# A Flamingo gated block on one core: waits by output half and part, bf16 rounding constants, and another order of the work

## The chip, the cores and the metric

The kernel runs on one core of a Trainium2 chip. The metric is the time of the program on the device in microseconds (us), the median of several runs; lower is better.

## What is computed

For 4 batches of 1024 tokens of width 1024 (32 tiles of 128 tokens), with `x` in float32:

```python
# attention over 64 learned sets per batch; only the sets named in itok may be chosen, the best two are mixed
q = layernorm(x) @ W_q.T + b_q
scores = (q @ desc_router.T) / 32, -inf where the set is not among the token's four
w = softmax over the two best sets
x = x + tanh(g_xattn) * (w @ ctx)
# a linear layer whose inputs went through float8 (e4m3) and back, per token and block of 128
xd = per_token_dequant(layernorm(x))        # q = fp8(v * 448 / amax), then q * amax / 448
wd = per_block_dequant(weight)              # one amax for each block of 128 x 128
out = (xd @ wd.T) as bfloat16
x = x + tanh(g_ffn) * out
```

## The kernel before

Five instruction streams are written out by hand, one for each engine, and they meet only at semaphores: SP starts transfers, POOL (GpSimd), ACT (ScalarE), PE (TensorE) and DVE (VectorE) compute. What a stream does, and when, is a list of calls of small functions: first a prologue, written call by call, then `slot(k, live)`, the work of one tile's pitch, run in a loop of four tiles and, at the end, for the slots in which fewer and fewer stages are live.

**The weights (prologue only).** The 1024 x 1024 weight is held as 8 row blocks. For each block `w` the chain is: `largest` (DVE) finds the largest value of each 128 columns; for a group of blocks (two, two and four blocks) `turn_maxima` and `spread_maxima` (PE) with `block_maxima` and `block_scales` (DVE) make one scale for each 128 x 128 block; `w_scale_up` (ACT) multiplies; then the value is rounded to the float8 grid: `w_magic` (DVE, two instructions: the AND keeps the exponent bits, the second multiplies and takes a maximum, which gives a constant), `w_add_magic` (POOL) adds the constant, and `w_rounded` (POOL, for block 5 DVE) takes it away again, result in bf16; `w_dequantise` (POOL for even blocks, ACT for odd ones) scales back. `w_high` (ACT) writes an fp16 copy, `w_low` (DVE) the fp16 rest, and SP turns both by DMA (`turn_w_high`, `turn_w_low`) into `wt`.

**The router (prologue only).** PE folds the router into W_q (`fold_part` 0 to 3), DVE takes its mean (`router_mean`), ACT and PE make `fold` (`fold_less_mean`, `turn_fold`, `fold_cols`).

**A tile.** `turn_x`, `scores`, `turn_scores` (PE, float32) with `x_cols` and `scores_rows` (ACT) give the scores; `x_stats`, `top_two`, `choice`, `softmax` (DVE) and `exp_second` (ACT) choose two sets; `turn_choice` and `mix_sets` (PE) and `add_sets` (DVE) add them. Then `centre`, `squares` (ACT), `tile_maxima`, `variance`, `tile_scales` (DVE), `rstd_x1` (POOL), `scale_tile` (ACT), `magic` (DVE), `add_magic` (POOL), `rounded` (DVE), `dequantise` (POOL) do to the tile what was done to the weights; `high` (ACT) and `low` (DVE) split it, SP turns it (`turn_high`, `turn_low`), and `layer(t, h, part)` multiplies: for each output half `h` (512 columns, one PSUM bank, `psF0` and `psF1`) three parts of 8 matmuls each, high x high, high x low, low x high. `layer_half` (ACT) copies a half out, `gated` (ACT) and `gated_sum` (POOL) finish the tile, SP stores it.

Before the change `layer` of the first tile waits, ahead of its first matmul, for all 16 turned pieces of the weights. One semaphore, `ffn_ready`, counts finished halves, and one, `ob_done`, counts copied halves, so the halves have to come in the order 0, 1. The constants `ec` are float32.

## Time and profile before

| | us |
|---|---|
| median of 3 runs (532.29 to 533.71) | 533.62 |
| the profiled execution, its own time | 532.08 |
| its span in the profile | 530.3 |
| PE busy | 472.1 |
| DVE busy | 413.4 |
| ACT busy | 346.0 |
| POOL busy | 302.4 |

The span is what the profile shows from the first to the last instruction; 1.78 us of the execution's own time lie outside it. Busy time of matmuls is modelled from their starts, so that a busy PE need not be one at its peak; the granted clock (PEclk) is that of TensorE, in tenths of full speed, in 40 equal slices of 13.26 us. A timeline row gives start, duration, engine, line, operation, the tile written and read with its shape, and in brackets how long the engine was idle ahead of it and who released it. Starts of neighbouring instructions on an engine can lie a little closer than the durations say, because the end of one overlaps the start of the next by some 0.07 to 0.1 us.

### The profile page before, as it was taken

How to read it: one execution, taken by the hardware profiler on the slowest of the kernel's cores; microseconds unless marked ns; L12 is line 12 of the kernel's file. 1: busy time of each engine (PE TensorE's matmuls, PEld its weight loads, DVE VectorE, ACT ScalarE, POOL GpSimd, SP SyncE). 2: the span in 40 equal slices, each digit the busy share in tenths (PEclk: the TensorE clock that was granted, in tenths of full speed). 3: DMA queues.
4: the chain of work that ended last, by engine and by line, in shares of the span. 5: the costliest groups of instructions: out<-in, count | busy, mean ns of one | idle time of the engine just before them, and what ended most of it. 6: DMA issues, size and time to landing. Idle time of an engine off the chain costs nothing.

```text
span 530.3 us, 8367 instructions
## 1 busy us (share of the span) xinstructions
PE 472.1 (89%) x2580; PEld 238.0 (45%) x2580; DVE 413.4 (78%) x930; ACT 346.0 (65%) x718; POOL 302.4 (57%) x196
## 2 busy tenths in 40 slices
PE   1855431999999999999999999999999999999986
PEld 1253311444555544555555545555544455544333
DVE  3699989788878778877887778788888778788731
ACT  1575973667777776677666677666666766666641
POOL 6577985455555555555555555555555555555541
PEclk9965755799999999999999999999999999999999
DMA  8962456435435444444334444444443344323332
GB/s 294 409 190 46 93 110 124 66 85 164 120 109 118 119 119 119 119 119 116 104 104 112 117 119 119 119 119 119 119 117 111 111 116 119 81 66 88 84 88 91
DMA packets 97782, 64.47 MB, mean 122 GB/s; under 512 B 86812, under 2 KB 86820, under 8 KB 97764
## 3 DMA queue, kind: packets, MB, share of 16 engines
q1 hardware_dynamic: 96624, 63.98, 44.3%
q10 hardware_dynamic: 1140, 0.28, 0.3%
q8 instruction: 8, 0.13, 0.1%
q14 instruction: 10, 0.08, 0.0%
HBM read 26.50 MB, written 16.78 MB: 82 GB/s over the span
## 4 chain that ended last, share of the span: by engine, by line
PE 74%; DVE 10%; POOL 8%; issue 3%; ACT 2%; DMA 2%; DVEq 0%; ACTq 0%; POOLq 0%
PE psF L955 56%; PE psM L937 6%; PE psG L908 5%; PE psX L897 4%; POOL w_rows L475 2%; DVE amax L1208 2%; DVE lo L1103 1%; POOL xv L527 1%; POOL qb L341 1%; DMA r_rows<-in_L_xattn_desc_router 1%; ACT xv L614 1%; POOL xv L533 1%; DVE ec L1223 1%; POOL w_rows L485 1%; DVE qb L1236 1%
## 5 line engine op out<-in xcount | busy, mean ns | idle before, releaser
L955 PE MATMUL psF<-wt,late 128*128 128x512 f16 x1536 | 348.1, 380 | 2.0 <-ACT ob L699 1.9
L955 PEld LDWEIGHTS psF<-wt,late 128*128 128x128 f16 x1536 | 145.9, 98 | 189.7 <-issue 29.3
L527 POOL TENSOR_TENSOR xv<-xv,ec 128x1024 f32<-128x1024 f32 x32 | 75.4, 2356 | 142.9 <-DVE ec L1226 142.9
L614 ACT ACTIVATE xv<-xv,up 128x128 f32<-128x128 f32 x256 | 78.2, 388 | 61.8 <-DVE up L1214 61.8
L533 POOL TENSOR_TENSOR xv<-qb,down 128x1024 f32<-128x1024 bf16 x32 | 61.6, 1925 | 51.9 <-DVE qb L1236 51.9
L1182 DVE SCALAR_TENSOR_TENSOR late<-psM,prob,xs 128x1024 f32<-128x1024 f32 x32 | 41.1, 1284 | 50.1 <-PE psM L937 50.0
L540 POOL TENSOR_TENSOR late<-late 128x1024 f32<-128x1024 f32 x31 | 73.0, 2354 | 3.8 <-ACT late L709 3.8
L693 ACT ACTIVATE hi<-xv 128x1024 f16<-128x1024 f32 x32 | 33.8, 1057 | 37.9 <-POOL xv L533 37.9
L699 ACT ACTIVATE ob<-psF,pow 128x512 bf16<-128x512 f32 x64 | 43.1, 680 | 20.6 <-PE psF L955 20.6
L672 ACT ACTIVATE xv<-late,negm 128x1024 f32<-128x1024 f32 x32 | 36.8, 1149 | 26.1 <-DVE negm L1187 26.1
L897 PE MATMUL psX<-ident,xs 128*128 128x128 f32 x256 | 36.9, 292 | 10.8 <-DMA xs<-in_x 9.4
L1236 DVE TENSOR_TENSOR qb<-xv,ec 128x1024 bf16<-128x1024 f32 x32 | 39.2, 1225 | 4.8 <-POOL xv L527 4.1
L1243 DVE TENSOR_TENSOR lo<-xv,hi 128x1024 f16<-128x1024 f32 x32 | 40.0, 1251 | 3.1 <-ACT hi L693 3.1
L937 PE MATMUL psM<-sets,mix 64*128 64x512 f32 x128 | 39.0, 688 | 2.5 <-ACT mix L658 2.5
L1128 DVE BATCH_NORM_STATS2 st<-xs 128x6 f32<-128x512 f32 x64 | 41.0, 682 | 0.0
L908 PE MATMUL psG<-xt,fold 128*64 128x128 f32 x512 | 38.5, 297 | 2.4 <-ACT xt L644 2.4
L897 PEld LDWEIGHTS psX<-ident,xs 128*128 128x128 f32 x256 | 32.5, 152 | 18.0 <-DMA xs<-in_x 11.3
L1200 DVE TENSOR_REDUCE acmax<-xv 128x8 f32<-128x1024 f32 x32 | 38.7, 1209 | 0.0
L908 PEld LDWEIGHTS psG<-xt,fold 128*64 128x64 f32 x512 | 30.2, 147 | 16.3 <-issue 13.7
L709 ACT ACTIVATE late<-ob,gates 128x1024 f32<-128x1024 bf16 x31 | 35.6, 1148 | 1.6
L678 ACT ACTIVATE squared<-xv 128x1024 bf16<-128x1024 f32 x32 | 33.8, 1056 | 1.0
L644 ACT ACTIVATE xt<-psX 128x1024 f32<-128x1024 f32 x32 | 32.1, 1004 | 0.0
(94 smaller groups left out, 477.7 us busy)
## 6 DMA issues: line engine op xcount, KB each, us to landing
xs<-in_x SPq DMA_DIRECT2D x32, 512.0 KB, 3.3
out_x<-late SPq DMA_DIRECT2D x31, 512.0 KB, 2.8
w_rows<-in_L_ffn_weight SPq DMA_DIRECT2D x8, 512.0 KB, 11.8
late<-in_L_xattn_W_q SPq DMA_DIRECT2D x4, 1024.0 KB, 13.1
sets<-in_ctx SPq DMA_DIRECT2D x2, 512.0 KB, 18.0
late<-hi SPq DMA_TRANSPOSE x32, 3.1
late<-lo SPq DMA_TRANSPOSE x32, 3.1
out_x<-late SPq DMA_DIRECT2D x2, 256.0 KB, 2.0
```

The source lines that it names most:

```text
L527: pool.tensor_tensor(xv[:, r, :], xv[:, r, :], ec[:, r, :].bitcast(F32), ALU.add).then_inc(t_done, 1)
L533: pool.tensor_tensor(blocks(xv[:, r, :]), blocks(qb[:, r, :]), wide(down[:, r, :]), ALU.mult).then_inc(xd_done, 1)
L540: pool.tensor_tensor(x1[:, t.place, :], x1[:, t.place, :], gy[:, t.place % R2, :], ALU.add).then_inc(fin_done, 1)
L614: ins = act.activation(dst[:, fs], src[:, fs], ACT.Copy, scale=cols[:, f:f + 1])
L699: act.activation(ob[:, r, h * HALF:(h + 1) * HALF], psF[h][:], ACT.Copy, scale=pow2[:, h:h + 1]).then_inc(ob_done, 1)
L897: mm = pe.transpose(psX[:, k, :], xs[:, t.place, k * P:(k + 1) * P], ident[:])
L908: mm = pe.matmul(ps_sct[odd * N:(odd + 1) * N, :], fold[:, f, :], xt[:, t.place % R2, f, :], start=(f < 2), stop=(f >= KB - 2))
L937: mm = pe.matmul(psM[:, h, :], mix[rows, r, :], sets[rows, t.place, :], start=True, stop=True)
L955: mm = pe.matmul(psF[h][:], rows[:, r, k, :], wt[:, w, k, h * HALF:(h + 1) * HALF], start=(part == 0 and k == 0), stop=(part == 2 and k == ...
L1128: dve.bn_stats(st1[:, r, h, :], xs[:, t.place, h * HALF:(h + 1) * HALF]).then_inc(bn1_done, 1)
L1182: dve.scalar_tensor_tensor(out=x1[:, t.place, :].rearrange("p (h c) -> p h c", h=NH), in0=psM[:], scalar=prob[:, r:r + 1], in1=xs[:, t.pla ...
L1236: dve.tensor_tensor(qb[:, r, :], xv[:, r, :], ec[:, r, :].bitcast(F32), ALU.subtract).then_inc(q_done, 1)
```

## The change

`ec` becomes a 16-bit tile. The AND reads only the upper 16 bits of each float32 (a step of two 16-bit elements) and writes uint16; the second instruction works on it as bf16; POOL's addition and the subtractions read one float32 and one bf16 operand. The first tile's `layer` waits, at each half and part, only for the weights that this half and part read. `ffn_ready` and `ob_done` become one semaphore for each half, so that the halves' parts may be interleaved. The order of calls is new in the prologue and in the slots of all five streams.

(The first `slot` in it is that of DVE, the second that of PE; `w_magic` changes as `magic` does; the lines from `w_high(7)` on are ACT's, ahead of the first layer.)

```diff
-        ec = sb("ec", [P, R2, D], I32)
+        ec = sb("ec", [P, R2, D], U16)
...
+        def upper(ap):
+            return ap.bitcast(U16).rearrange("p (c two) -> p c two", two=2)[:, :, 1]
...
             def magic(t):
...
-                dve.tensor_scalar(ec[:, r, :], xv[:, r, :].bitcast(I32), EXPONENT_BITS, None,
+                dve.tensor_scalar(ec[:, r, :], upper(xv[:, r, :]), EXPONENT_BITS >> 16, None,
                                   ALU.bitwise_and).then_inc(e_done, 1)
                 dve.wait_ge(e_done, count(t))
-                dve.tensor_scalar(ec[:, r, :].bitcast(F32), ec[:, r, :].bitcast(F32), ROUND_MUL, ROUND_MIN,
+                dve.tensor_scalar(ec[:, r, :].bitcast(BF16), ec[:, r, :].bitcast(BF16), ROUND_MUL, ROUND_MIN,
                                   ALU.mult, ALU.max).then_inc(c_done, 1)
...
-                pool.tensor_tensor(xv[:, r, :], xv[:, r, :], ec[:, r, :].bitcast(F32), ALU.add).then_inc(t_done, 1)
+                pool.tensor_tensor(xv[:, r, :], xv[:, r, :], ec[:, r, :].bitcast(BF16), ALU.add).then_inc(t_done, 1)
...
-                dve.tensor_tensor(qb[:, r, :], xv[:, r, :], ec[:, r, :].bitcast(F32), ALU.subtract).then_inc(q_done, 1)
+                dve.tensor_tensor(qb[:, r, :], xv[:, r, :], ec[:, r, :].bitcast(BF16), ALU.subtract).then_inc(q_done, 1)
...
             def layer(t, h, part):
                 r = t.place % R2
+                if t.static() and t.number() == 0 and part < 2:
+                    for odd in range(2):
+                        pe.wait_ge((w_ht_turned, w_lt_turned)[part][odd], 16 * (h + 1) * HB // 2)
                 if part == 0:
-                    if t.static() and t.number() == 0 and h == 0:
-                        for odd in range(2):
-                            pe.wait_ge(w_ht_turned[odd], 16 * OB // 2)
-                            pe.wait_ge(w_lt_turned[odd], 16 * OB // 2)
-                    if h == 0:
-                        pe.wait_ge(ht_turned[r], turns(t))
-                    wait_past(pe, ob_done, t.plus(-1), NH, h)
-                if h == 0 and part == 2:
+                    pe.wait_ge(ht_turned[r], turns(t))
+                    wait_past(pe, ob_done[h], t.plus(-1))
+                if part == 2:
                     pe.wait_ge(lt_turned[r], turns(t))
...
                 if part == 2:
-                    mm.then_inc(ffn_ready, 1)
+                    mm.then_inc(ffn_ready[h], 1)
...
             def slot(k, live):
+                if live(-1):
+                    add_sets(k.plus(-1))
+                if live(0):
+                    top_two(k)
...
             def slot(k, live):
...
                 if live(-2):
+                    layer(k.plus(-2), 0, 0)
+                    layer(k.plus(-2), 1, 0)
                     layer(k.plus(-2), 0, 1)
+                    layer(k.plus(-2), 1, 1)
                     layer(k.plus(-2), 0, 2)
...
             w_high(7)
+            scale_tile(first(1))
             high(first(0))
-            scale_tile(first(1))
+            x_cols(first(4))
             mix_cols(first(2))
```

The slot of DVE now reads, in order: `add_sets(k-1)`, `top_two(k)`, `tile_maxima(k-1)`, `variance(k-1)`, `tile_scales(k-1)`, `choice(k)`, `low(k-2)`, `magic(k-1)`, `softmax(k)`, `x_stats(k+1)`, `rounded(k-1)`: one tile goes from the sum to its rounding within one slot. Before, `tile_scales` of a tile and its `magic` stood in two successive slots. The slot of ACT begins `centre(k-1)`, `squares(k-1)`, `high(k-2)`, `x_cols(k+1)`, `exp_second(k)`, `scale_tile(k-1)`. The slot of POOL is `rstd_x1(k-1)`, `add_magic(k-1)`, `rstd_x(k+1)`, `dequantise(k-1)`, `gated_sum(k-3)`.

Three places of the order, of the program before and then of the changed one. The first is PE from the fold of the router to the scales of the third group of weight blocks. L884 (L889 in the changed file) is `fold_part`, L848 (L853) `router_bias`, L897 (L902) `turn_x`, L857 (L862) `turn_fold`, L868 (L873) `turn_maxima`, L874 (L879) `spread_maxima`, L908 (L913) `scores`, L918 (L923) `turn_scores`. Before:

```order
L884 MATMUL psF<-late,r_t 64x512 x8
L848 MATMUL psS<-r_t,bq_cols 128x64 x8
L897 MATMUL psX<-ident,xs 128x128 x8
L857 MATMUL psM<-pair,fold_rows 128x64 x8
L868 MATMUL psM<-ident,w_amax 32x128
L874 MATMUL psM<-blk_diag,ones 128x32
L897 MATMUL psX<-ident,xs 128x128 x8
L908 MATMUL psG<-xt,fold 64x128 x8
L918 MATMUL psS<-ident,sct 128x128
L926 MATMUL psM<-ident,chosen 128x128
L897 MATMUL psX<-ident,xs 128x128 x8
```

Changed:

```order
L889 MATMUL psF<-late,r_t 64x512 x8
L853 MATMUL psS<-r_t,bq_cols 128x64 x8
L889 MATMUL psF<-late,r_t 64x512 x8
L862 MATMUL psM<-pair,fold_rows 128x64 x8
L902 MATMUL psX<-ident,xs 128x128 x8
L913 MATMUL psG<-xt,fold 64x128 x8
L902 MATMUL psX<-ident,xs 128x128 x8
L923 MATMUL psS<-ident,sct 128x128
L873 MATMUL psM<-ident,w_amax 32x128
L913 MATMUL psG<-xt,fold 64x128 x8
L879 MATMUL psM<-blk_diag,ones 128x32
L923 MATMUL psS<-ident,sct 128x128
```

The bias of the router now stands between two pieces of the fold, and the third group's maxima are turned and spread only behind two tiles' transposes and the first tile's scores, where before they followed the fold directly.

The second place is DVE at the end of the weights: L1103 is `w_low`, L1128 to L1133 `x_stats`, L1140 to L1149 `top_two`, L1200 `tile_maxima`, L1194 `variance`, L1208 to L1214 `tile_scales`, L1223 and L1226 the two instructions of `magic`, L1236 `rounded`. Before, from the first tile's `magic` on:

```order
L1223 TENSOR_SCALAR ec<-xv 128x1024
L1226 TENSOR_SCALAR ec<-ec 128x1024
L1128 BN_STATS st<-xs 128x6 x2
L1130 BN_AGGR mv<-st 128x2
L1133 TENSOR_SCALAR ve<-mv 128x1
L1103 TENSOR_TENSOR lo<-w_rows,hi 128x1024
L1128 BN_STATS st<-xs 128x6 x2
L1130 BN_AGGR mv<-st 128x2
L1133 TENSOR_SCALAR ve<-mv 128x1
L1236 TENSOR_TENSOR qb<-xv,ec 128x1024
L1103 TENSOR_TENSOR lo<-w_rows,hi 128x1024
L1208 TENSOR_SCALAR amax<-acmax,rstd 128x8
```

Changed, up to the second tile's `tile_scales`:

```order
L1149 MAX_INDEX idx<-top,masked 128x8
L1223 TENSOR_SCALAR ec<-xv 128x1024
L1226 TENSOR_SCALAR ec<-ec 128x1024
L1200 TENSOR_REDUCE acmax<-xv 128x8
L1194 TENSOR_SCALAR ve<-sumsq 128x1
L1103 TENSOR_TENSOR lo<-w_rows,hi 128x1024
L1236 TENSOR_TENSOR qb<-xv,ec 128x1024
L1208 TENSOR_SCALAR amax<-acmax,rstd 128x8
L1211 RECIPROCAL ainv<-amax 128x8
L1212 TENSOR_SCALAR down<-amax 128x8
L1214 TENSOR_SCALAR up<-ainv,rstd 128x8
L1103 TENSOR_TENSOR lo<-w_rows,hi 128x1024 x2
```

The statistics of two later tiles have left this stretch; the second tile's maxima stand in it, and behind its scales (L1208 on) come the last two `w_low`.

The third place is PE ahead of the first layer, L926 (L931) being `turn_choice`, L937 (L942) `mix_sets`, L955 (L958) `layer`. Before, from the second tile's `mix_sets` on:

```order
L937 MATMUL psM<-sets,mix 128x512 x2
L897 MATMUL psX<-ident,xs 128x128 x16
L926 MATMUL psM<-ident,chosen 128x128
L908 MATMUL psG<-xt,fold 64x128 x8
L918 MATMUL psS<-ident,sct 128x128
L937 MATMUL psM<-sets,mix 128x512 x2
L955 MATMUL psF<-wt,late 128x512 x40
L908 MATMUL psG<-xt,fold 64x128 x8
L926 MATMUL psM<-ident,chosen 128x128
```

Changed:

```order
L942 MATMUL psM<-sets,mix 128x512 x2
L913 MATMUL psG<-xt,fold 64x128 x8
L902 MATMUL psX<-ident,xs 128x128 x8
L913 MATMUL psG<-xt,fold 64x128 x8
L931 MATMUL psM<-ident,chosen 128x128
L923 MATMUL psS<-ident,sct 128x128
L942 MATMUL psM<-sets,mix 128x512 x2
L958 MATMUL psF<-wt,late 128x512 x32
L902 MATMUL psX<-ident,xs 128x128 x8
L931 MATMUL psM<-ident,chosen 128x128
```

The fifth tile's scores (the L913 row ahead of the last L931) now stand ahead of the third tile's `turn_choice`; the sixth tile's `turn_x` moved from ahead of the layer into it.

## Rows read from the trace of the kernel before

**Rows 1.** The page: PE's busy time, and PE and its granted clock by slices.

```profile
PE 472.1 (89%) x2580; PEld 238.0 (45%) x2580; DVE 413.4 (78%) x930; ACT 346.0 (65%) x718; POOL 302.4 (57%) x196
PE   1855431999999999999999999999999999999986
PEclk9965755799999999999999999999999999999999
```

**Rows 2.** Chain that ended last, in order of time: start, us, what; `mix_sets` 25 tiles apart.

```profile
123.16 1.06 PE psM L937 x4
...
466.83 1.08 PE psM L937 x4
```

**Rows 3.** Timeline of PE, the last three layers (96 matmuls are two of them).

```profile
491.65 1.13 PE L937 MATMUL psM<-sets,mix 64*128 64x512 f32 x4
492.71 10.53 PE L955 MATMUL psF<-wt,late 128*128 128x512 f16 x48
...
505.10 21.15 PE L955 MATMUL psF<-wt,late 128*128 128x512 f16 x96 [1.86 <-ACT ob L699]
```

**Rows 4.** Timelines of DVE, ACT and POOL in the middle of the loop.

```profile
289.33 1.28 DVE L1182 SCALAR_TENSOR_TENSOR late<-psM,prob,xs 128x1024 f32<-128x1024 f32 x1 [1.85 <-PE psM L937]
...
297.33 2.44 ACT L614 ACTIVATE xv<-xv,up 128x128 f32<-128x128 f32 x8 [2.12 <-DVE up L1214]
...
301.31 2.36 POOL L527 TENSOR_TENSOR xv<-xv,ec 128x1024 f32<-128x1024 f32 x1 [4.54 <-DVE ec L1226]
```

**Rows 5.** Timelines of SP, ACT and PE ahead of the first layer.

```profile
91.83 1.33 SPq L391 DMA_TRANSPOSE wt<-hi  x1
...
92.31 1.06 ACT L693 ACTIVATE hi<-xv 128x1024 f16<-128x1024 f32 x1 [6.89 <-POOL xv L533]
...
93.90 1.98 PE L908 MATMUL psG<-xt,fold 128*64 128x128 f32 x16
...
96.22 2.08 PE L937 MATMUL psM<-sets,mix 64*128 64x512 f32 x4
98.23 9.26 PE L955 MATMUL psF<-wt,late 128*128 128x512 f16 x40
```

**Rows 6.** Timelines of POOL and DVE at the last weight block.

```profile
79.41 2.34 POOL L341 TENSOR_TENSOR qb<-w_rows,ec 128x1024 bf16<-128x1024 f32 x1
80.17 2.13 DVE L1223 TENSOR_SCALAR ec<-xv 128x1024 int32<-128x1024 int32 x1
```

**Rows 7.** Groups by line: shapes, count, busy us, mean ns, idle before.

```profile
L1226 DVE TENSOR_SCALAR ec<-ec 128x1024 f32<-128x1024 f32 x32 | 22.2, 694 | 1.1
L1187 DVE TENSOR_SCALAR negm<-sum 128x1 f32<-128x1 f32 x32 | 4.9, 154 | 1.1
L1236 DVE TENSOR_TENSOR qb<-xv,ec 128x1024 bf16<-128x1024 f32 x32 | 39.2, 1225 | 4.8 <-POOL xv L527 4.1 <-issue 0.3
L503 POOL TENSOR_TENSOR diff<-set_no,tok_f 128x512 f32<-128x512 f32 x3 | 3.2, 1057 | 0.2
L505 POOL TENSOR_TENSOR miss<-miss,diff 128x512 f32<-128x512 f32 x3 | 3.8, 1275 | 0.2
L540 POOL TENSOR_TENSOR late<-late 128x1024 f32<-128x1024 f32 x31 | 73.0, 2354 | 3.8 <-ACT late L709 3.8
L533 POOL TENSOR_TENSOR xv<-qb,down 128x1024 f32<-128x1024 bf16 x32 | 61.6, 1925 | 51.9 <-DVE qb L1236 51.9
```

**Rows 8.** Timelines of PE and DVE, fold of the router to block 4's constants.

```profile
25.93 2.00 PE L848 MATMUL psS<-r_t,bq_cols 128*128 128x64 f32 x16
28.97 0.21 DVE L1120 TENSOR_SCALAR fold_mean<-fold_sum 128x1 f32<-128x1 f32 x1
...
30.54 3.36 PE L857 MATMUL psM<-pair,fold_rows 128*128 128x64 f32 x16 [1.74 <-ACT fold_rows L728]
...
38.65 1.97 PE L897 MATMUL psX<-ident,xs 128*128 128x128 f32 x8
...
48.88 0.69 DVE L1089 TENSOR_SCALAR ec<-w_rows 128x1024 int32<-128x1024 int32 x1
```

More of the change, by code:

```diff
@@ L401, in turn_high @@
                 sp.wait_ge(hi_done, count(t))
-                wait_past(sp, ffn_ready, t.plus(-R2), NH)
+                for h in range(NH):
+                    wait_past(sp, ffn_ready[h], t.plus(-R2))
                 sp.dma_start_transpose(ht[:, r], hi[:, r, :]).then_inc(ht_turned[r], 16)
@@ L408, in turn_low @@
                 sp.wait_ge(lo_done, count(t))
-                wait_past(sp, ffn_ready, t.plus(-R2), NH)
+                for h in range(NH):
+                    wait_past(sp, ffn_ready[h], t.plus(-R2))
                 sp.dma_start_transpose(lt[:, r], lo[:, r, :]).then_inc(lt_turned[r], 16)
@@ L806, in slot @@
                     high(k.plus(-2))
+                if live(1):
+                    x_cols(k.plus(1))
                 if live(0):
@@ L1014, in slot @@
             def slot(k, live):
+                if live(1):
+                    scores(k.plus(1))
+                if live(0):
+                    mix_sets(k)
                 if live(2):
                     turn_x(k.plus(2))
-                if live(0):
-                    mix_sets(k)
-                if live(-2):
-                    layer(k.plus(-2), 0, 0)
                 if live(1):
@@ L1267, in _ @@
             largest(5)
+            largest(6)
             w_magic(2)
-            largest(6)
             largest(7)
-            mask_and_bias()
+            w_low(0)
             x_stats(first(0))
+            w_magic(3)
+            top_two(first(0))
             block_maxima(2)
-            w_magic(3)
-            w_low(0)
             x_stats(first(1))
             block_scales(2)
-            top_two(first(0))
+            x_stats(first(2))
             choice(first(0))
+            top_two(first(1))
+            softmax(first(0))
             w_magic(4)
             w_low(1)
-            x_stats(first(2))
+            x_stats(first(3))
+            w_low(2)
+            softmax(first(1))
             w_magic(5)
-            softmax(first(0))
+            choice(first(1))
             add_sets(first(0))
-            w_low(2)
-            top_two(first(1))
             w_magic(6)
@@ L1290, in _ @@
             tile_maxima(first(0))
+            w_low(3)
             variance(first(0))
-            softmax(first(1))
-            w_low(3)
-            choice(first(1))
+            add_sets(first(1))
+            w_magic(7)
             tile_scales(first(0))
-            w_magic(7)
-            add_sets(first(1))
             w_low(4)
+            top_two(first(2))
+            magic(first(0))
             tile_maxima(first(1))
```

233 lines of the change are left out of this document (115 added, 118 removed).

## The prediction

> **What bounds the kernel now.** I read the page's slices first, then the chain of waits in order of time, then the timelines of its two ends. The slices [rows 1] show three stages: about 98 us in which PE is half idle and its granted clock falls to 0.5, a long stretch in which PE is busy throughout at full clock, and a short end. In the long stretch the chain returns to `mix_sets` 25 tiles apart at 123.16 and 466.83 [rows 2], so a tile's pitch is 343.67 / 25 = 13.75 us, all PE. DVE has 1.85 us of waiting for PE in each pitch [rows 4]. What shortens DVE, ACT or POOL in the loop is worth nothing as long as PE sets the pitch; the change adds and removes no PE work. So the time is *first layer's start* + PE work + *idle PE at the end*.
>
> The start is 98.23 [rows 5], right behind `mix_sets` of the third tile. The last turned weights were issued at 91.83; the DMA view gives 3.3 us for such a transpose to land, so they were there at 95.1. **The wait for the weights is not the last one**, and splitting it by half and part removes nothing by itself. What ended last is a line: rounding of the first tile, `high` (92.31), then on PE the fifth tile's scores (93.90) and `mix_sets` (96.22).
>
> At the end PE idles because tiles come late: after the last `mix_sets` (491.65) three layers remain, and 1.86 us of idleness stands ahead of the last two [rows 3].
>
> **The loop.** First the new prices. The second instruction of `magic` took 694 ns for 1024 float32; the same operation on one element takes 154 [rows 7]. Halving the part that depends on elements gives 154 + 270 = 424 ns for bf16, an estimate. The AND reads 16-bit elements two apart; no row shows that form. Bounds: 0.42 (as the other) and 1.22 us (one element at a time, as the subtraction on the same 1024) [rows 7]. I take 0.69, its length now, because it still reads one operand from a tile of the same extent. The Trainium skill ("VectorE: DVE Perf Modes", What auto-detection actually checks) lets a one-source operation take two elements at once where source and destination lie in SBUF with an even extent, and asks step 1 only of the 16-bit pairing: by it the AND keeps 0.69 us and the second instruction gains; by the row of one element at a time the sum would end some 2.7 us later. No run shown here has the form.
>
> POOL's addition of float32 and bf16: bounds 1.90 (`dequantise`: bf16 by a broadcast) and 2.36 us (float32 by float32). 512 elements cost 1.06 with a broadcast operand and 1.27 without [rows 7]. Twice 1.06, less one fixed part of 2 x 1.27 - 2.35 = 0.2, is 1.9: `dequantise`'s price follows from its broadcast, not from bf16. So I take 2.30, near the upper end.
>
> The DVE slot is now a closed loop, since one tile goes from `add_sets` to `rounded` in it: `add_sets` to the end of `squares` 3.85 us (timeline of the loop), `high` 0.96, `x_cols` 0.91, `exp_second` 0.19 on ACT, `scale_tile` 2.48 to DVE's start, `magic` 0.73 + 0.42 = 1.15, hand-over 0.08, `add_magic` 2.30 and 0.03, `rounded` 1.14: 13.1 us. That is below PE's 13.75, with 0.65 to spare where 1.85 was. Pitch unchanged: 0 us.
>
> **The end.** Before, from the 30th `mix_sets` (466.83) to PE's end (505.10 + 21.15 = 526.25) were 59.4 us. The changed order leaves there five layers of 48 x 0.2157 = 10.36 (51.8), three `mix_sets` (3.2), one `scores` (1.0), one `turn_x` (1.0, moved behind), 0.4 of small transposes: 57.4. The last tile is ready about 20 us after its `mix_sets` (13.1 - 1.1 to the end of the rounding, less absent work, plus `dequantise` 2.0, `high` 1.1, transposing 3.2, and some 1.2 because DVE's loop is longer than PE's now shorter slots); two layers take 20.8. So PE need not wait: **-2.0 us**. From the first layer to the 30th `mix_sets` PE does the same work in both, 368.5 us.
>
> **The start.** From block 4 on, DVE and POOL take turns: a POOL operation and a DVE operation that reads two tensors, or many elements of one, don't run together. The AND at 80.17 took 2.13 us, not 0.69, because the last rounding held POOL from 79.41 to 81.75 [rows 6]; the Trainium skill ("GPSIMD Engine Reference", Key points) says the same of their shared SBUF interfaces. I add the new order's steps in three stretches, with the durations of the timelines.
>
> 1. To block 4's constants, before 48.88 [rows 8]. `router_bias` (25.93, 1.83 start to start) now lies inside the fold and the fold starts 0.3 earlier, so the fold's sum and mean end at about 28.6 instead of 29.18. Then, one behind the other: fold rows 1.3, `turn_fold` 3.36 [rows 8], `turn_x` 1.97 at the low clock [rows 8], `x_cols` 1.0, `scores` 1.98 [rows 5], `turn_x` 1.97, `turn_scores` 0.5, `top_two` 1.3, group 3's maxima 0.8, `x_stats` 1.7, scales 1.5, `x_stats` 1.65, `choice`, `top_two`, `softmax` 2.65: 50.3. Group 3's scales stood ahead of most of this before. If their last maxima operation meets POOL's rounding of block 3, due within 0.4 us of it, 1.7 us are added.
> 2. To the last rounding, before 81.75, so 32.9 us. Now `magic` 1.15 and `w_low` 1.1, four additions and three roundings of 2.3 (16.1), two `dequantise` 3.8, `rstd` 0.55, and DVE's turns between them: two `w_low` 2.3, three `magic` 3.45, one rounding 1.15, hand-overs 0.4: 30.0. Ends 80.3.
> 3. To the first layer, before 16.5 us. Now `w_low` 1.15, `top_two` 1.3, `magic` 1.15, `add_magic` 2.4, `w_low` 1.15, `rounded` 1.15, `dequantise` 2.0, `up` 0.2, the second tile's `scale_tile` 2.45, which ACT does ahead of `high` 1.05, `x_cols` 0.95, `scores` 1.95, `turn_choice` 0.45, copy 0.3, `mix_sets` 2.1 [rows 5]: 19.75. Ends 100.05.
>
> Against 98.23: **+1.8 us**; +3.5 if group 3 is blocked. The lower bound is the saving felt in full and no hop longer: nine `magic` at 0.27, sixteen additions and subtractions at 0.05, one `x_stats` of 1.7 moved out: -5.0.
>
> **Sum.** +1.8 - 2.0 = -0.2, shaded to -0.8 because POOL's unknown price lies nearly all on the cheap side. The profiled execution took 532.08, 1.54 below the median of the runs shown; against it the sum gives 531.3, against the median **532.8**, which I predict. A change under 0.3% (1.6 us) can hardly be told from none in this kernel.
>
> **Rivals.**
>
> - *POOL is faster on bf16.* At 1.90 instead of 2.30, seven operations of stretch 2 and one of stretch 3 save 8 x 0.4 = 3.2: 533.4 - 3.2 = 530.2. For it: `dequantise` at 1.90 has a bf16 operand. Against: the broadcast rows explain that price.
> - *The AND goes one element at a time (slower than before).* At 1.22 us, five `magic` on the line of stretches 2 and 3 cost 5 x 0.53 = 2.7 more: 536. It decides from an AND of about 1.05 us on. Its place is the first 98 us; the loop would still fit, 13.1 + 0.53 = 13.6.
> - *DVE's loop passes PE's pitch.* `x_stats` now stands just ahead of `rounded`, so that POOL's `rstd_x` (0.55) can slip in before it. With that and a slow AND the loop is 14.2, and 27 pitches x 0.43 put the time near 545; it decides from 0.65 us on.
> - *The new order loses nothing ahead of the layer.* Start at 93.2: 533.6 - 5.0 - 2.0 = 526.6. Against: the hops of stretch 1.
>
> **Chances.** Forecast 0.40 (531.5 to 535.3 with both ends of stretch 1), faster POOL 0.30, slow AND 0.18, DVE's loop 0.06, nothing lost 0.06. Of the forecast's share about 0.18 falls below -1.6 us and 0.20 above +1.6. Faster: 0.27 + 0.06 + 0.07 = 0.40; slower: 0.14 + 0.06 + 0.08 + 0.01 = 0.29; same 0.31. The range 527.0 to 539.5 takes in both POOL prices, both AND prices and both ends of stretch 1 together, and leaves out the last two rivals for the most part.
>
> **What would show it.** Right: `mix_sets` 13.75 us apart; no idle PE in the last three layers; the first layer starting right behind `mix_sets`, between 98 and 102; block 4's constants at 50 or later; `ec` rows of 0.69 and 0.42; POOL's rows at 2.3. Wrong: another pitch; DVE in front of PE in the chain of the loop; a layer that waits for turned weights; POOL's rows near 1.9; a start ahead of 97.

## The result and the profile after

The changed kernel takes **525.62 us** (median of 523.53, 526.14, 525.10 and 527.07), the kernel before 533.50 on the same chip: ratio 0.9858, 95% interval 0.9835 to 0.9881. That is faster by 1.4%, clear of the noise, and below the forecast range. With two later series (16 executions in all, 523.53 to 528.24) its median is 527.0, the lower end of that range; the profiled execution of 523.53 was its fastest, so I show a second one (526.96) beside it further down.

The page: PE's busy time and slices, which answer [rows 1].

```profile
PE 467.9 (90%) x2580; PEld 239.7 (46%) x2580; DVE 393.9 (76%) x930; ACT 344.7 (66%) x718; POOL 320.1 (61%) x196
PE   2874421999999999999999999999999999999996
PEclk9965565999999999999999999999999999999999
```

The same three stages. The chain of waits in the loop, `mix_sets` 25 tiles apart [rows 2]:

```profile
117.81 1.06 PE psM L942 x4
...
459.92 1.06 PE psM L942 x4
```

(459.92 - 117.81) / 25 = **13.684** us a tile instead of 13.747. Timelines in the middle of the loop [rows 4]:

```profile
294.90 1.61 POOL L522 TENSOR_TENSOR rstd<-ve,neg_half 128x1 f32<-128x1 f32 x1
...
296.91 1.28 DVE L1182 SCALAR_TENSOR_TENSOR late<-psM,prob,xs 128x1024 f32<-128x1024 f32 x1 [0.81 <-PE psM L942]
```

DVE's closed loop fits under PE's pitch with 0.81 us to spare. POOL's `rstd_x` did not get in ahead of `rounded`, as the rival about the loop had it: it shows 1.61 us instead of 0.55 because `rounded`, from 294.87 on, holds it.

Timeline of PE at the end [rows 3]:

```profile
485.32 1.13 PE L942 MATMUL psM<-sets,mix 64*128 64x512 f32 x4
486.38 31.25 PE L958 MATMUL psF<-wt,late 128*128 128x512 f16 x144
```

The last three layers run as one row of 144 matmuls with no idle PE. Groups by line (shapes, count | busy us, mean ns | idle before) [rows 7]:

```profile
L534 POOL TENSOR_TENSOR xv<-xv,ec 128x1024 f32<-128x1024 f32 x32 | 68.1, 2129 | 151.2 <-DVE ec L1226 151.2
L547 POOL TENSOR_TENSOR late<-late 128x1024 f32<-128x1024 f32 x31 | 73.1, 2359 | 4.8 <-ACT late L714 4.8
L1236 DVE TENSOR_TENSOR qb<-xv,ec 128x1024 bf16<-128x1024 f32 x32 | 39.2, 1225 | 7.2 <-POOL xv L534 5.7
L1223 DVE TENSOR_SCALAR ec<-xv 128x1024 uint16<-128x1024 uint16 x32 | 22.2, 693 | 16.2 <-ACT xv L618 16.2
L1226 DVE TENSOR_SCALAR ec<-ec 128x1024 bf16<-128x1024 bf16 x32 | 13.7, 427 | 1.1
```

The AND takes 693 ns (taken: 690), the second instruction 427 (estimated: 424), POOL's addition of float32 and bf16 (L534) 2129 (taken: 2300; bounds 1900 and 2360).

Timelines of DVE and POOL, from group 3's last maxima operation (L1060, a 32 x 32 product) to the last weight rounding (L342) [rows 6, 8]:

```profile
40.25 0.23 DVE L1060 TENSOR_SCALAR blk_diag<-ident,blk_amax 32x32 f32<-32x32 f32 x1
40.35 2.14 POOL L342 TENSOR_TENSOR qb<-w_rows,ec 128x1024 bf16<-128x1024 f32 x1
...
47.81 0.79 DVE L1089 TENSOR_SCALAR ec<-w_rows 128x1024 uint16<-128x1024 uint16 x1
...
72.64 2.12 POOL L342 TENSOR_TENSOR qb<-w_rows,ec 128x1024 bf16<-128x1024 f32 x1
```

and of SP, ACT and PE ahead of the first layer [rows 5]:

```profile
91.12 1.34 SPq L401 DMA_TRANSPOSE wt<-lo  x1
...
87.39 1.05 ACT L697 ACTIVATE hi<-xv 128x1024 f16<-128x1024 f32 x1
...
89.41 1.97 PE L913 MATMUL psG<-xt,fold 128*64 128x128 f32 x16 [16.73 <-ACT xt L648]
...
92.15 1.44 PE L942 MATMUL psM<-sets,mix 64*128 64x512 f32 x4 [0.15 <-ACT mix L662]
93.52 7.08 PE L958 MATMUL psF<-wt,late 128*128 128x512 f16 x32
```

The first layer starts at 93.52 instead of 98.23. The same places in the second profile of the changed kernel (label a_again):

```profile
41.71 2.08 DVE L1060 TENSOR_SCALAR blk_diag<-ident,blk_amax 32x32 f32<-32x32 f32 x1
41.63 2.13 POOL L342 TENSOR_TENSOR qb<-w_rows,ec 128x1024 bf16<-128x1024 f32 x1
...
51.14 0.80 DVE L1089 TENSOR_SCALAR ec<-w_rows 128x1024 uint16<-128x1024 uint16 x1
...
75.97 2.12 POOL L342 TENSOR_TENSOR qb<-w_rows,ec 128x1024 bf16<-128x1024 f32 x1
...
95.48 1.54 PE L942 MATMUL psM<-sets,mix 64*128 64x512 f32 x4 [0.15 <-ACT mix L662]
96.95 3.41 PE L958 MATMUL psF<-wt,late 128*128 128x512 f16 x15
```

Here group 3's product came 0.08 us behind the start of POOL's rounding and took 2.08 us instead of 0.23; in the first profile it came 0.10 us ahead. Everything behind it is 3.3 to 3.4 us later (1.3 of that was there at block 3's constants already: 36.91 and 38.20), and the layer starts at 96.95. Of the seven profiles with this order and bf16 constants, four show 2.08 or 2.09 us here, three 0.23. From block 3's constants to block 4's are 12.93 to 12.95 us in the four and 10.78 to 10.90 in the three, so the collision costs 2.0 to 2.2 us.

Who comes first can be read from the traces. In all seven POOL's rounding begins 3.43 or 3.44 us behind block 3's constants. DVE's product stands behind `top_two` (it begins with L1140), and that waits for PE's `turn_scores` (L923). First the profile without the collision, then the second one:

```profile
38.24 0.27 PE L923 MATMUL psS<-ident,sct 128*128 128x128 f32 x1
38.55 0.28 DVE L1140 SCALAR_TENSOR_TENSOR half_sc<-psS,rstd,bias 128x64 f32<-128x64 f32 x1 [0.48 <-PE psS L923]
```

```profile
39.55 0.42 PE L923 MATMUL psS<-ident,sct 128*128 128x128 f32 x1
40.01 0.28 DVE L1140 SCALAR_TENSOR_TENSOR half_sc<-psS,rstd,bias 128x64 f32<-128x64 f32 x1 [0.66 <-PE psS L923]
```

The granted clock is 1.00 over `turn_scores` in the first and 0.50 in the second. In all three profiles without the collision `turn_scores` takes 0.27 us and the product comes 3.21 to 3.34 us behind block 3's constants; in the other four it takes 0.42 us and the product comes at 3.51 or 3.52, just behind POOL. So the collision hangs on whether TensorE's clock has risen by then. No run forces the clock either way, and why it has risen in some executions only is open.

**Where the 5.1 us went** (526.96 against the 532.08 of the profile before): start 98.23 to 96.95, -1.3; first layer to the fifth tile's `mix_sets`, 24.86 to 24.21, -0.65; 25 pitches, -1.6; 30th `mix_sets` to PE's end, 59.4 to 57.7, -1.7. Sum -5.2. The first profile has -4.7 in the place of -1.3. Between the medians lie 6.4 us: the one profile of the kernel before is of an execution 1.3 us below its median, and where a median execution of it spends that time no trace shows.

### The profile page after: what moved, and what is told of

It reads as the page before. It is cut to its first block, busy times and chain, and to the rows that moved or that the text cites. A ratio compares the mean times of both kernels' runs of the same rounds, so it can differ in the third digit from the quotient of the medians.

```text
span 521.7 us, 8336 instructions
## 1 busy us (share of the span) xinstructions
PE 467.9 (90%) x2580; PEld 239.7 (46%) x2580; DVE 393.9 (76%) x930; ACT 344.7 (66%) x718; POOL 320.1 (61%) x196
## 4 chain that ended last, share of the span: by engine, by line
PE 86%; DVE 5%; ACT 2%; issue 2%; DMA 2%; POOL 1%; DVEq 0%; SPq 0%; ACTq 0%; POOLq 0%
PE psF L958 64%; PE psM L942 6%; PE psG L913 6%; PE psX L902 6%; PE psF L889 2%; DMA w_rows<-in_L_ffn_weight 1%; ACT xv L618 1%; DVE ec L1089 1%; PE psM L862 1%; PE psM L931 1%; PE psS L923 1%; POOL qb L342 1%; DVE up L1214 0%; DVE w_amax L1051 0%; DVEq L1129 0%
## 5 line engine op out<-in xcount | busy, mean ns | idle before, releaser
L958 PE MATMUL psF<-wt,late 128*128 128x512 f16 x1536 | 339.7, 379 | 0.0
L958 PEld LDWEIGHTS psF<-wt,late 128*128 128x128 f16 x1536 | 150.1, 98 | 172.4 <-issue 2.4
L534 POOL TENSOR_TENSOR xv<-xv,ec 128x1024 f32<-128x1024 f32 x32 | 68.1, 2129 | 151.2 <-DVE ec L1226 151.2
L913 PE MATMUL psG<-xt,fold 128*64 128x128 f32 x512 | 38.5, 298 | 31.7 <-ACT xt L648 31.7
L913 PEld LDWEIGHTS psG<-xt,fold 128*64 128x64 f32 x512 | 30.2, 147 | 47.0 <-ACT xt L648 35.7
L522 POOL TENSOR_TENSOR rstd<-ve,neg_half 128x1 f32<-128x1 f32 x32 | 47.2, 1475 | 4.3 <-DVE ve L1133 2.6
L1236 DVE TENSOR_TENSOR qb<-xv,ec 128x1024 bf16<-128x1024 f32 x32 | 39.2, 1225 | 7.2 <-POOL xv L534 5.7
L902 PEld LDWEIGHTS psX<-ident,xs 128*128 128x128 f32 x256 | 31.4, 155 | 20.6 <-issue 20.4
L1128 DVE BATCH_NORM_STATS2 st<-xs 128x6 f32<-128x512 f32 x64 | 40.8, 679 | 0.0
L1200 DVE TENSOR_REDUCE acmax<-xv 128x8 f32<-128x1024 f32 x32 | 38.9, 1216 | 1.3 <-ACT xv L676 1.2
L942 PE MATMUL psM<-sets,mix 64*128 64x512 f32 x128 | 38.3, 677 | 1.0 <-ACT mix L662 1.0
L902 PE MATMUL psX<-ident,xs 128*128 128x128 f32 x256 | 38.8, 301 | 0.0
L662 ACT ACTIVATE mix<-psM 128x128 f32<-128x128 f32 x32 | 8.8, 275 | 42.2 <-PE psM L931 42.1
```

What stands on the lines that cost most here:

```text
L522: pool.tensor_tensor(rstd1[:, r:r + 1], ve1[:, r:r + 1], neg_half[:], ALU.pow).then_inc(rstd1_done, 1)
L534: pool.tensor_tensor(xv[:, r, :], xv[:, r, :], ec[:, r, :].bitcast(BF16), ALU.add).then_inc(t_done, 1)
L902: mm = pe.transpose(psX[:, k, :], xs[:, t.place, k * P:(k + 1) * P], ident[:])
L913: mm = pe.matmul(ps_sct[odd * N:(odd + 1) * N, :], fold[:, f, :], xt[:, t.place % R2, f, :], start=(f < 2), stop=(f >= KB - 2))
L942: mm = pe.matmul(psM[:, h, :], mix[rows, r, :], sets[rows, t.place, :], start=True, stop=True)
L958: mm = pe.matmul(psF[h][:], rows[:, r, k, :], wt[:, w, k, h * HALF:(h + 1) * HALF], start=(part == 0 and k == 0), stop=(part == 2 and k == ...
```

## Experiments

Times are medians; in brackets the 95% interval of the ratio to the kernel before, measured on the same chip (532.8 to 533.4 in every series).

### Which part carries the gain

The kernel before with bf16 constants alone (`ec` as a 16-bit tile, `upper()` in the ANDs, five `bitcast(BF16)`):

> The kernel before with the bf16 rounding constants alone: old order on every engine, old waits. Theory A (the start moved because a POOL rounding step costs 2.13 instead of 2.36 us and a DVE one 0.27 us less): on the line from block 4's constants to the first layer stand 8 POOL operations (8 x 0.23 = 1.8) and 5 of DVE (5 x 0.27 = 1.35), so the first layer starts about 3.2 us earlier (95.0 instead of 98.23), pitch and end as before, time about 530.4. Theory B (the new order alone moved the start): first layer within 1 us of 98.23, time 533. In both the pitch stays at 13.75, since PE sets it.

528.63 [0.9885, 0.9934]. First layer at 95.54 (-2.7), from there to the fifth tile's `mix_sets` 24.40 us (-0.5), pitch 13.747, and the end shorter by 0.8: PE's idle time ahead of the last two layers is 1.38 instead of 1.86. Theory A holds for the start; the gain at the end I had not expected.

The changed kernel with float32 constants (the same lines the other way):

> The changed kernel with its rounding constants as float32 again: new order and split waits, old prices. Theory A (the prices moved the start): first layer at 96.7 or later (93.52 + 3.2). Theory B (the order moved it): first layer at 94.5 or earlier. Pitch: DVE's loop had 0.81 us to spare for each tile and gets about 0.27 (DVE) + 0.23 (POOL) + 0.05 longer, so the pitch stays near 13.68 in both; if the bf16 price is what the new loop needs, DVE stands in the chain of the loop and the pitch rises above 13.75. Time: A about 528.8, B about 526.5.

528.98 [0.9884, 0.9934], first layer 99.18, pitch 13.684. So the new loop does not need the cheap constants, and the start does. Its timelines of DVE and POOL:

```profile
41.69 0.36 DVE L1060 TENSOR_SCALAR blk_diag<-ident,blk_amax 32x32 f32<-32x32 f32 x1
42.10 2.35 POOL L342 TENSOR_TENSOR qb<-w_rows,ec 128x1024 bf16<-128x1024 f32 x1
```

With float32 constants POOL's rounding begins 0.4 us *behind* the product, 3.92 us behind block 3's constants instead of 3.43: DVE's second instruction is 0.27 us longer, POOL's addition 0.22. So the cheaper constants are what brings the two together.

The changed kernel with the old order ahead of the loop (steps that the new slots need done are put behind the old ones, four that they do later are left to them):

```diff
-            turn_maxima(0)
             turn_router()
+            turn_maxima(0)
...
             low(first(0))
+            softmax(first(2))
+            magic(first(1))
+            add_sets(first(2))
+            rounded(first(1))
...
```

> The changed kernel (bf16 constants, split waits, new slots of the loop and of the end) with the steps ahead of the loop in the order of the kernel before, as far as the new slots allow (what they need done earlier is added behind the old steps). Theory B (the new order ahead of the layer carries part of the 4.7 us): first layer starts where it does in the kernel before with bf16 alone, at 95 to 98, 1.5 us or more later than 93.52; pitch 13.68 and end as in the changed kernel; time 527.5 to 530. Theory A (prices alone): start within 0.7 us of 93.52, time 525.6 to 526.5.

525.16 [0.9821, 0.9871]. Neither theory came out as I put it: the start (96.91 in an execution of 526.10) is no later than in the typical execution of the changed kernel, and the time is below both forecasts. Beside the changed kernel on one chip:

> The changed kernel once more, so that the next three stand beside it on one chip. Expected from its ten executions so far: median 526 to 527.2, spread 523.5 to 528.2.

> The old order ahead of the loop with everything else of the change, beside the changed kernel on one chip. Theory 'the new order ahead of the layer costs time (stretch 1 grows by the collision of group 3's maxima with POOL)': 1 to 2.5 us faster than the changed kernel, 524.7 to 526, with a spread below 1.5 us. Theory 'the order is worth nothing either way, the first difference was between chips': within 0.5 us of the changed kernel.

Changed kernel 527.00 [0.9858, 0.9899], old order 524.95 [0.9823, 0.9867]: **the new order ahead of the layer costs 2.0 us.** The intervals still touch; over all executions the medians are 527.0 (16 of them) and 525.16 (11). The same old order with float32 constants, so the new slots alone:

> Old order ahead of the loop, float32 constants, split waits and the new slots: the new slots alone. Theory 'slots and bf16 constants act in different places and add': the kernel before with bf16 alone gained 4.8 us, and with old order, bf16 and new slots 8.3, so the slots are worth 3.5: 529.5 to 530.3, pitch 13.684, 71.5 to 71.8 us from the 29th mix_sets to PE's end, first layer where it was before (98 to 99.5). Rival 'the new slots, with a tile's line inside one slot, need the cheaper constants': pitch above 13.70 or idle PE in the last three layers, 531 or more.

530.17 [0.9923, 0.9965]: -3.2. Constants and slots add: with the old slots bf16 gives 4.8 us (533.4 to 528.6), with the new ones 5.1 (530.2 to 525.1). But what the new order is worth depends on the constants: 2.0 us slower with bf16, and with float32 rather faster (530.17 to 528.98, on two chips and with overlapping intervals, so that these 1.2 us are not shown).

### The split wait

```diff
-                if t.static() and t.number() == 0 and part < 2:
-                    for odd in range(2):
-                        pe.wait_ge((w_ht_turned, w_lt_turned)[part][odd], 16 * (h + 1) * HB // 2)
+                if t.static() and t.number() == 0 and part == 0 and h == 0:
+                    for odd in range(2):
+                        pe.wait_ge(w_ht_turned[odd], 16 * OB // 2)
+                        pe.wait_ge(w_lt_turned[odd], 16 * OB // 2)
```

> The changed kernel, but its first layer waits for all 16 turned pieces of the weights ahead of its first matmul, as the kernel before did. Theory 'the split wait hardly matters': the last piece is issued at 91.12 and lands about 3.2 us later, at 94.4, so the layer starts 0.9 us later than 93.52; some of it comes back behind, because the layer's pieces then run without a pause: 0.5 to 0.9 us slower, 526.1 to 526.5. Rival 'the split carries the gain of the start': the layer starts 3 us later or more, 528.5.

527.00 [0.9846, 0.99] at first, and beside the changed kernel (527.08) on one chip:

> The first layer again waits for all 16 turned pieces, beside the changed kernel on the same chip. The first trial had 527.0, with 1.26 us of idle PE ahead of its first layer, and ran that layer's first matmuls at half clock until about 101. Theory 'the split is worth the idle time and the clock that goes with it': 1.3 to 2.5 us slower than the changed kernel on this chip. Theory 'it is worth nothing, the difference was the start of that execution': within 0.6 us.

528.84 [0.9878, 0.9942], 1.8 us slower; the intervals overlap, since both kernels scatter, so the loss is not clear of the noise. Its timeline of PE, then windows (stretch: us, PE busy, weight loads, DVE, ACT, POOL, granted clock, DMA) of it and of the changed kernel (a_again):

```profile
92.74 2.08 PE L942 MATMUL psM<-sets,mix 64*128 64x512 f32 x4 [0.15 <-ACT mix L662]
...
96.17 3.14 PE L959 MATMUL psF<-wt,late 128*128 128x512 f16 x7 [1.36 <-DMA wt<-lo]
```

```profile
92.00:96.00 4.00, 2.66 (x6) 0.69 (x6) 3.23 (x3) 0.28 (x1) 3.09 (x2) 0.50 1.23 135
96.00:100.00 4.00, 3.83 (x10) 1.35 (x11) 2.89 (x11) 3.52 (x6) 0.55 (x1) 0.50 1.04 309
100.00:104.00 4.00, 4.00 (x20) 1.86 (x19) 3.16 (x9) 2.51 (x9) 0.00 (x0) 0.99 0.47 92
```

```profile
92.00:96.00 4.00, 3.11 (x20) 2.36 (x22) 2.20 (x6) 0.96 (x2) 2.78 (x3) 0.50 0.80 145
96.00:100.00 4.00, 4.00 (x19) 1.40 (x16) 3.40 (x10) 1.31 (x2) 2.67 (x1) 0.96 1.04 227
```

PE idles 1.36 us for the last low part, and the clock stays at its lower level, 0.50, through 96 to 100, although PE is busy for 3.83 of these 4 us; in the changed kernel, where PE does not pause, it is 0.96. From the third `mix_sets` to the fifth are 29.54 us instead of 25.68. These 3.9 us are the wait (1.4), the layer's first 32 matmuls (8.98 instead of 7.08) and 0.5 in `mix_sets` (2.08 instead of 1.54). The last stands *ahead* of the wait, so the clock was late there for another reason. The profile of the first series has the same picture: 2.08 us, a wait of 1.26, then 8.60 for the 32 matmuls. In the four profiles of the new order in which `mix_sets` takes 2.08 us too and the 32 matmuls follow at once, they take 7.09 to 7.88. In the last kernel tried below (old order, `rounded` early) the clock was up before such a pause, and the pause cost only itself:

```profile
92.25 1.46 PE L942 MATMUL psM<-sets,mix 64*128 64x512 f32 x4
95.09 8.79 PE L958 MATMUL psF<-wt,late 128*128 128x512 f16 x40 [1.38 <-DMA late<-hi]
```

The granted clock is 1.00 from the layer's first matmul on. So the wait seems to cost more than itself only where it comes before the clock has risen; that rests on two profiles against two (the fourth is the kernel with `mix_sets` ahead, below), and no run tests it by itself. In the old order:

> As the kernel with the old order ahead of the loop, but its first layer waits for all 16 turned pieces at once. In the old order the last piece is issued at 90.56, lands by 94, and the layer starts at 96.91 behind mix_sets: theory 'there the split is worth nothing': within 0.4 us of the kernel with the old order. Rival 'the split is worth 1.5 us in any order': 1.2 us or more slower.

523.85 [0.9822, 0.9864] beside 524.95: nothing lost. There the last piece is issued at 87.88, 6.3 us before the layer starts at 94.22 behind `mix_sets`; in the new order it was issued at 91.80, 3.0 us before `mix_sets` ended. So if the split is worth anything, it is because the new order brings the weights late to the layer.

### The collision at group 3

> The changed kernel once more, unaltered, for the comparisons on this chip and for how far its executions differ: the theory 'its start varies from execution to execution because small DVE operations of the first 20 us wait for POOL's token mask' expects a spread of 3 to 4 us (523.5 to 527.1 so far), and a profile whose fold starts up to 1 us later than 14.36 and whose first layer starts up to 3 us later than 93.52. Pitch 13.68 to 13.69 and 57.7 us from the 30th mix_sets to PE's end in any case. Median 525.1 to 526.1.

527.08, with the rows shown above. Maxima ahead of block 3's constants:

```diff
             x_stats(first(0))
+            block_maxima(2)
             w_magic(3)
             top_two(first(0))
-            block_maxima(2)
```

(on PE `turn_maxima(2)` goes behind the first `turn_x`, `spread_maxima(2)` behind the first `scores`)

> The changed kernel, but group 3's block maxima (turn_maxima and block_maxima of group 2 in the code) come ahead of block 3's rounding constants and of top_two, where DVE otherwise waits for ACT. In the repeat of the changed kernel the last of them, a 32 x 32 product that takes 0.23 us, took 2.08, because POOL's rounding of block 3 had begun 0.08 us before it; in the first profile it came 0.1 us before that rounding and was not held. Theory 'this collision is what lengthens stretch 1 in the typical execution': the product takes 0.23, block 4's constants stand at 48.5 to 49.5 instead of 51.1, first layer 1.5 to 2.5 us earlier than 96.95, median 524.6 to 525.6, and a smaller spread. Rival 'the following steps wait for ACT or PE anyway': block 4's constants at 50.5 or later, median within 0.7 us of 527.1.

524.83 [0.9840, 0.9875], spread 1.5 us. Timelines of DVE and POOL:

```profile
36.33 0.23 DVE L1060 TENSOR_SCALAR blk_diag<-ident,blk_amax 32x32 f32<-32x32 f32 x1
40.53 2.13 POOL L342 TENSOR_TENSOR qb<-w_rows,ec 128x1024 bf16<-128x1024 f32 x1
```

The product is 4.2 us ahead of the rounding and doesn't meet it; block 4's constants stand at 48.11, the layer at 94.47. Repeated in another series:

> The changed kernel with group 3's maxima early, repeated beside another kernel on one chip: 524.4 to 525.5, spread below 2 us, and again no 2 us product at group 3, if the collision was the cause; 526.5 or more if its first result was the chip's.

525.00 [0.9826, 0.9864], the layer at 95.05. In both profiles 11.02 us lie between block 3's constants and block 4's, as without the collision and 1.9 less than with it. So the collision is most of what the new order costs. This kernel is the changed one with three calls moved; its ratios are 0.9857 and 0.9845, those of the changed kernel in its repeats 0.9890 and 0.9879.

### PE's order in the loop

In the kernel before, `turn_scores` behind `mix_sets`, then (apart) `turn_x` behind `mix_sets`:

```diff
+                if live(1):
+                    turn_scores(k.plus(1))
                 if live(-2):
                     layer(k.plus(-2), 0, 0)
-                if live(1):
-                    turn_scores(k.plus(1))
```

> The kernel before with one thing moved: in a slot, turn_scores stands right behind mix_sets instead of inside the layer's first half, so PE changes between float32 and fp16 matmuls three times each way in a tile instead of four. Theory 'the pitch fell by 0.063 us because the changed slot has two such changes instead of four': pitch 13.72 instead of 13.747 (half of 0.063 gone). Rival 'a hand-over from another engine shortened the pitch': 13.747 unchanged. Time within 1 us of before in both.

> The kernel before with one thing moved: in a slot PE's turn_x stands behind mix_sets instead of ahead of it, so it follows another float32 operation, as in the changed kernel. In the traces turn_x takes 0.97 us from start to start behind the layer and 0.93 behind mix_sets. Theory 'an operation's place in PE's queue sets its price': pitch 13.71 instead of 13.747. Rival 'the shorter pitch has another origin': 13.747.

Each ran once (534.55 and 535.28). Both pitches *rose*, to 13.793. The theory of counted changes between float32 and fp16 falls, and the place of `turn_x` alone isn't enough either. Timeline of PE in the second:

```profile
317.36 1.13 PE L937 MATMUL psM<-sets,mix 64*128 64x512 f32 x4
318.42 1.09 PE L897 MATMUL psX<-ident,xs 128*128 128x128 f32 x8
319.35 1.89 PE L955 MATMUL psF<-wt,late 128*128 128x512 f16 x8
...
329.33 1.89 PE L955 MATMUL psF<-wt,late 128*128 128x512 f16 x8
```

From start to start, the same to 0.01 us in every tile looked at: `turn_x` 0.97 behind the layer, 0.93 behind `mix_sets`; eight matmuls of the layer 1.73 ahead of `turn_x` or `turn_choice`, 1.82 ahead of `mix_sets` or `scores`; `turn_scores` 0.17 behind `mix_sets`, 0.11 behind `turn_x` or the layer. What stands *behind* `turn_x` counts too: the 0.97 are always ahead of `mix_sets`. In the first layer of the changed kernel (a_again, PE at full clock) `turn_x` stands between the layer and `turn_choice`, and takes 0.87:

```profile
103.87 1.04 PE L902 MATMUL psX<-ident,xs 128*128 128x128 f32 x8
104.74 0.27 PE L931 MATMUL psM<-ident,chosen 128*128 128x128 f32 x1
```

The field ahead of the shapes (rows*columns of an operation's weights) sorts these prices: `scores` has 128*64, `mix_sets` 64*128, everything else in the loop 128*128. The operation ahead of such a one takes 0.09 to 0.10 us longer; behind one, a float32 operation takes 0.06 longer and a piece of the layer 0.01 or nothing; between `scores` and `mix_sets` nothing is paid. That makes 0.20 us a tile in the kernel before (0.10 in `turn_x`, 0.09 in the layer, 0.01) and 0.15 in the changed slot (0.09 in the layer, 0.06 in `turn_x`), where `scores` and `mix_sets` stand together, so that PE leaves the 128*128 form once a tile instead of twice. In the first kernel above it makes 0.25, in the second 0.24. Against the kernel before that is -0.05, +0.05 and +0.04, where -0.063, +0.046 and +0.046 were measured; some 0.01 more lies in the layer, which comes in two pieces instead of four. That no other engine sets the pitch shows with float32 constants, where it is 13.684 too. That this form makes the price, and not something else in these two operations, no run tests by itself.

### Starting the layer earlier still

On the changed kernel, `mix_cols(2)` and `mix_sets(2)` ahead of `x_cols(4)` and `scores(4)`:

> The changed kernel, but ahead of the first layer the third tile's turn_choice, mix_cols and mix_sets go before the fifth tile's x_cols and scores, which no one needs before the second tile's layer. In the changed kernel mix_cols of tile 2 waited 2.47 us for PE, of which scores(4) took 1.97 at half clock. Theory 'the last line ahead of the first layer is PE's own queue': mix_sets(2) starts near 89, the layer right behind scores(4) near 92.1, when the first tile's turned rows have just landed (issued 88.47, 3.2 us): 1 to 1.5 us faster than the changed kernel. Rival 'the layer then waits for turned rows or weights instead': start at 93 or later, within 0.5 us of the changed kernel.

527.03 against 527.08: the rival. `mix_sets` came at 92.08, the layer at 96.89, now behind the first tile's turned rows (PE idles 1.03 us for them; the clock had risen before, and the layer's 32 matmuls take 7.07). So these first:

```diff
             w_high(7)
-            scale_tile(first(1))
             high(first(0))
-            x_cols(first(4))
+            scale_tile(first(1))
             mix_cols(first(2))
+            x_cols(first(4))
```

(on SP `turn_w_high(7)` goes ahead of the first tile's `turn_high`, on PE `scores(4)` behind the layer's first part)

> The changed kernel, but on ACT the first tile's rounding to fp16 (high) goes ahead of the second tile's scaling, mix_cols of the third tile ahead of x_cols of the fifth, on SP the last block's high part ahead of the first tile's, and on PE scores of the fifth tile behind the first part of the first layer. In the trial with mix_sets ahead the layer waited 1.03 us for the first tile's turned rows, issued at 91.73 behind a scaling of 2.44 us. Theory 'the first tile's turned rows are now the last wait': they are issued 2 us earlier, the layer starts at 94 to 95 instead of 96.9, median 524.5 to 526. Rival 'the second tile, scaled 1 us later, or the weights hold the layer instead': within 0.7 us of 527.1.

527.49 [0.9875, 0.9927]. Timelines of PE and DVE:

```profile
93.88 3.45 PE L958 MATMUL psF<-wt,late 128*128 128x512 f16 x8
97.26 1.09 PE L913 MATMUL psG<-xt,fold 128*64 128x128 f32 x16
98.29 5.35 PE L958 MATMUL psF<-wt,late 128*128 128x512 f16 x24
...
91.69 0.69 DVE L1223 TENSOR_SCALAR ec<-xv 128x1024 uint16<-128x1024 uint16 x1 [2.89 <-ACT xv L618]
```

The layer did start at 93.88, but this execution is one without the collision at group 3. From block 4's constants to the layer are 45.2 us, against 45.7 and 45.8 in the two profiles of the changed kernel above: the edit itself gained 0.5 or 0.6. Behind, it lost more: from the layer's start to the fifth tile's `mix_sets` are 26.9 us instead of 24.2. PE has no idle time there. Its 2.7 us are `scores(4)`, 1.03 from start to start, which stood ahead of the layer before, and the layer's first eight matmuls, 3.38 from start to start instead of 1.73, at the lower clock. The second tile's `magic`, which waited 2.89 us for its scaling, was not on that path. With early maxima as well:

> Both edits together. If they act on different stretches of one line, their gains add: first layer at 92 to 93, median 522 to 524, below every kernel so far.

526.37 [0.9855, 0.9894]: 1.5 slower than early maxima alone, so the gains do not add. In the old order, the first tile's `rounded` ahead of two other steps:

> The old order ahead of the loop, with one step moved on DVE: rounded of the first tile right behind x_stats of the fourth, ahead of block 7's low part and x_stats of the fifth. In the trace POOL's addition for that tile ended at 84.2, and rounded ran at 86.89. Theory 'the first tile's line (rounded, dequantise, high, turning) ends last': 1.5 to 2.5 us faster than the old order, 523 to 524. Rival 'the low parts and the third tile's choice, which come later now, end last instead': within 0.7 us.

524.56 [0.9828, 0.9865] beside 524.95: the rival again, though not for its reason: `mix_sets` came at 92.25, and the layer waits 1.38 us for the first tile's turned rows, as its row further up shows. Here and with `mix_sets` ahead another line ends last as soon as one is shortened: the start of the layer is no longer held by a single line.

## Why the prediction was wrong

Forecast -0.2, shaded to -0.8; measured -7.9 in the first series, -6.4 over all. That the first series lies 1.4 us below the range is luck of the draw in part, since its fastest execution escaped the collision; the size was missed in any draw, and so was the sign of the change in the start. By the profiles, and counted with the collision, the forecast is +1.5 and the measured sum -5.2. Of the 6.7 us between them 4.8 lie in the start, 1.6 in the pitch and 0.65 in the first slots; the end goes the other way by 0.3.

- **Prices.** The AND and the second instruction are right to 3 ns. The Trainium skill ("VectorE: DVE Perf Modes", What auto-detection actually checks) has a one-source operation in SBUF take two elements at once where the extents are even. The trace agrees for a step of two: the AND takes 693 ns where DVE's subtraction of two tensors takes 1225 for as many elements. POOL's "2.30, near the upper end" was mis-sized: 2.13, between both readings of the rows.
- **The loop.** "That is below PE's 13.75": right (0.81 spare, 0.65 predicted). "Pitch unchanged: 0 us" failed: -1.6, from the neighbours of PE's own operations, which I never looked at because no PE work is added. "From the first layer to the 30th `mix_sets` PE does the same work in both" fell with it, and by another 0.65 in the first slots.
- **The end.** -2.0 predicted, -1.7 measured, no idle PE: right.
- **The start**, +1.8, is the term that failed most. Its parts, with the collision that I had priced at +1.7 and left out of the middle value: stretch 1 to 52.0, measured 51.14; stretch 2 30.0, measured 26.95 (51.14 to 78.09); stretch 3 19.75, measured 18.86. The collision was real and is the typical case, so leaving it out is not what made the start too late. Stretch 2 is where it failed. POOL's ten operations there, at what they take unhindered (seven of 2.12, two of 1.90, one of 0.55), make 19.2 us where I took 20.45: 1.2 us of the 3.05. DVE's turns added 7.7 us to that line (four of POOL's seven took 3.0, and POOL idled for 3.5), where I added 9.55 one behind the other: the other 1.8. Part of what DVE does runs beside POOL.
- **The direction of the order** was right with bf16: ahead of the layer the new order loses, 2.0 us by the pair on one chip. But the loss is the collision, not the longer line of stretch 1: without the collision block 4's constants stand at 47.81, 48.41 and 48.68, and not at 50.3.
- **What I under-priced is bf16**: 1.8 us in my sum (5 x 0.27 + 8 x 0.06), 4.8 to 5.1 measured, because it acts on the line ahead of the layer, in the first slots and at the end alike (-2.7, -0.5 and -0.8 in its profile).
- **"Splitting removes nothing by itself"** holds for the old order (523.85 without, 524.95 with). In the new one both profiles without the split show PE waiting, 1.26 and 1.36 us; the loss in the medians (0 and 1.8 us) is not clear of the noise.
- **Rivals.** "POOL is faster" came half-way true. "The new order loses nothing ahead of the layer" has the nearest time (526.6, start 93.2) and the wrong reason. A slow AND and a DVE loop above PE's pitch did not happen.

## What to carry to other kernels

Ahead of a loop that one engine fills, price a cheaper operation by every place where its engine's line ends last, the ramp and the drain too. Don't add two engines' turns as if they never overlapped: take one engine's line at its unhindered durations, and see in the trace how much the other's turns lengthen it. Busy time alone doesn't show that, since an operation that is held counts as busy. Where two engines exclude each other, see which short operation comes within some tenths of a microsecond of a long one: an edit that speeds up one of them can turn a pass into a collision, and here moving the short one into idle time cost nothing. An earlier start of the saturated engine is worth something only if its work behind the start is the same and as fast: compare a later point, as the fifth `mix_sets` here. Before calling a saturated engine's time fixed, compare the same instruction's time between different neighbours, on both sides.

## What the hardware showed that I had not expected

A DVE product of 32 x 32, 0.23 us long, takes 2.08 when POOL's subtraction of two tensors (the rounding) began 0.08 us earlier, and 0.23 when POOL begins 0.10 later; a small operation is held as the large AND of [rows 6] was. The Trainium skill ("GPSIMD Engine Reference", Key points) says that the two share SBUF interfaces, and the rows agree. Whether the product is held goes by TensorE's granted clock in these traces: 0.27 us for a transpose of PE ahead of it without the collision, 0.42 with it. A pause of PE of 1.36 us ahead of the clock's rise was followed by 4 us at 0.50, and one of 1.38 us behind the rise left the clock at 1.00. POOL adds float32 and bf16 in 2.13 us, float32 and float32 in 2.36. Eight matmuls in fp16 take 1.82 us ahead of `scores` or `mix_sets`, whose weights are 128*64 and 64*128, and 1.73 ahead of a float32 transpose, whose weights are 128*128; eight such transposes take 0.97 ahead of `mix_sets` and 0.87 between neighbours of 128*128.
